# A graph attention kernel: the key transposes move to the front of VectorE's step

### What is the reference?

```python
Q = (node_features @ Wq.T + bq).reshape(-1, NUM_HEADS, HEAD_DIM)
K = (node_features @ Wk.T + bk).reshape(-1, NUM_HEADS, HEAD_DIM)
V = (node_features @ Wv.T + bv).reshape(-1, NUM_HEADS, HEAD_DIM)
scores = jnp.einsum('ehd,egd->ehg', Q[src], K[tgt]) * scale
attn = jax.nn.softmax(scores, axis=-1)
msg = jnp.einsum('ehg,egd->ehd', attn, V[tgt]).reshape(-1, HIDDEN_DIM)
msg = msg + edge_emb[edge_types]
out_e = msg @ Wo.T + bo
messages = jax.ops.segment_sum(out_e, src, num_segments=N_NODES)
```

### What does the change do?

In each step of VectorE the transpose of the keys of quad q+4 is moved from behind `tops` to the front of the step. All operations, buffers and waits stay as they are.

```diff
                     for k in range(16):
                         q = i * 16 + k
+                        if not (last and k >= 12):
+                            keys(q + 4, (k + 4) % RING, k % 2, i * 2 + (k + 4) // RING + 1)
                         if not (last and k == 15):
                             weights(q + 1, (k + 1) % 2)
                         if not (last and k >= 14):
                             tops(q + 2, k % 2)
-                        if not (last and k >= 12):
-                            keys(q + 4, (k + 4) % RING, k % 2, i * 2 + (k + 4) // RING + 1)
                         if k % 4 == 1 and not (last and k >= 9):
                             queries(i * 4 + (k + 7) // 4, ((k + 7) // 4) % 2)
```

### What did one profiled run look like?

The page is one execution under the profiler, slowest core; times in us unless marked ns, Lnnn a source line. Parts: engine busy times, 40 slices in busy tenths (PEclk is TensorE's granted clock), DMA queues, the critical chain, the costliest instruction groups (busy, mean ns, idle before and its releaser), DMA issues. The chain is left out here.

```text
span 10372.6 us, 205563 instructions
## 1 busy us (share of the span) xinstructions
PE 5684.2 (55%) x66314; PEld 4863.7 (47%) x66314; DVE 5553.1 (54%) x14353; ACT 4192.8 (40%) x11148; POOL 7118.9 (69%) x7462
## 2 busy tenths in 40 slices
PE   6754444443677777777766654444444544444443
PEld 4444444443676776666655543333333333333332
DVE  7865555564777777777765543333333333333333
ACT  1265555554788888888866630000000000000001
POOL 0077777777777777777765527777777577777775
PEclk6555555555889889988987765555555555555555
DMA  2232222221777766776788942222222222222222
GB/s 88 81 110 97 104 99 104 99 101 66 216 205 205 206 206 205 205 205 206 206 166 153 152 96 52 53 53 52 53 53 52 51 52 52 53 52 53 52 53 53
DMA packets 470357, 1145.96 MB, mean 110 GB/s; under 512 B 179895, under 2 KB 224019, under 8 KB 443557
## 3 DMA queue, kind: packets, MB, share of 16 engines
q0 software_dynamic: 357888, 873.78, 33.1%
q1 hardware_dynamic: 110024, 259.95, 6.9%
q10 hardware_dynamic: 1949, 4.33, 0.1%
HBM read 1100.92 MB, written 39.84 MB: 110 GB/s over the span
## 5 line engine op out<-in xcount | busy, mean ns | idle before, releaser
L1498 POOL DMA_INDIRECT arena<-h_tab,arena x3232 | 3060.0, 947 | 1059.7 <-issue 973.5
L1576 PE MATMUL psum<-arena 128*128 128x128 f32 x6464 | 1673.2, 441 | 2398.8 <-DMA arena<-h_tab,arena 1727.3
L1576 PEld LDWEIGHTS psum<-arena 128*128 128x128 f32 x6464 | 1439.3, 328 | 2632.8 <-issue 2632.8
L960 ACT ACTIVATE arena<-arena,sortbuf 128x256 f32<-128x256 f32 x4864 | 2002.5, 494 | 554.3 <-PE psum L1149 548.0
L646 POOL DMA_INDIRECT recs<-arena x1616 | 1585.2, 981 | 928.7 <-issue 495.8
L1544 DVE TENSOR_SCALAR arena<-iota,arena,keepbuf 128x128 f32<-128x128 f32 x3232 | 1115.8, 364 | 1668.8 <-PE psum L1576 1233.6
L1137 PE MATMUL psum<-arena 128*128 128x128 f32 x9728 | 1478.9, 316 | 713.5 <-DVE arena L1041 505.1
L1137 PEld LDWEIGHTS psum<-arena 128*128 128x128 f32 x9728 | 1382.1, 225 | 886.8 <-issue 706.1
L1508 ACT ACTIVATE arena<-keepbuf 128x8 int32 x404 | 84.1, 208 | 3980.3 <-PE psum L1576 3930.4
L940 POOL DMA_INDIRECT sortbuf<-kv_tab,sortbuf x1216 | 1158.5, 953 | 446.8 <-issue 340.8
L940 POOL DMA_INDIRECT keepbuf<-kv_tab,sortbuf x912 | 865.5, 949 | 293.7 <-issue 261.3
(11 more groups left out here) (267 smaller groups left out, 8241.2 us busy)
## 6 DMA issues: line engine op xcount, KB each, us to landing
arena<-r_row SPq DMA_DIRECT2D x101, 1024.0 KB
arena<-node_row SPq DMA_DIRECT2D x101, 1024.0 KB
arena<-h_tab,arena POOLq DMA_INDIRECT x3232, 2.5
recs<-arena POOLq DMA_INDIRECT x1616
sortbuf<-kv_tab,sortbuf POOLq DMA_INDIRECT x1216
keepbuf<-kv_tab,sortbuf POOLq DMA_INDIRECT x912
kv_tab<-arena SPq DMA_DIRECT2D x49, 256.0 KB, 2.0
q_tab<-arena SPq DMA_DIRECT2D x49, 128.0 KB, 1.9
```

The lines of the kernel that those rows point to most:

```text
L960: last = nc.scalar.activation(em[par][:, :, :, u, :], w4, ACT.Copy, scale=um[:, u:u + 1])
L1498: nc.gpsimd.indirect_dma_start(rows_in[t], None, h_tab[layer], bass.IndirectOffsetOnAxis(ap=idx[u][:, t % GE:t % GE + 1], axis=0)).then_in ...
L1576: nc.tensor.matmul(PS[t // GE][:, 0:P], ohw[t % 4], rows_in[t], start=t % GE == 0, stop=t % GE == GE - 1).then_inc(s_mm, 1)
```

### How long did it take before?

| | before |
|---|---|
| time, median of 3 runs | 10352.94 us (10336.9 to 10358.49) |
| the profiled execution | 10374.38 us, span 10372.6 us |
| busy share of the span: POOL, PE, DVE, ACT | 69%, 55%, 54%, 40% |
| attention, about 2480 to 6030 us of the span | 608 quads |
| key transpose (L1041), mean | 1.24 us |
| `weights`, from 4699.52 us, four instructions | 0.59, 0.35, 0.42, 0.45 us |
| `tops`, two instructions | 0.39, 0.42 us; the key transpose follows at 4702.12 us |
| scores of a quad (L1137), values of a quad (L1149) | 2.02 to 2.05 us, 1.10 to 1.18 us |

### What was predicted before the run?

It took GpSimd's gather issues, 5.3 us a quad, to bound most of the attention. A cost of 0 to 20 us in the first stretch and 25 us in the last 810 us summed to +35 us: 10,388 us, range 10,345 to 10,465.

### Faster or slower?

About level: a run takes 0.17% more time than it did.

The changed kernel took 10362.47 us (median of 17 runs) against 10346.05 us for the kernel before (17 runs): a ratio of 1.0017, 95% interval 1.0011 to 1.0023.

What follows compares the result with a forecast made beforehand.

Steps and rivals of the forecast that it cites:

- GpSimd's issues set the pace of the full batches: Most of the attention: GpSimd is the limit, 1.25 us an issue, 4.25 issues or 5.3 us a quad.
- Buffers come free up to 2.6 us later: After a landing: weights and tops stand between key transpose and scores, so buffers come free up to 2.6 us later.
- The spare time of 5.9 us absorbs most of that, cost 0 to 20 us: First stretch: one buffer had 5.9 us between values read and next gather, absorbing most delay; cost 0 to 20 us.
- The padded batches lose about 25 us: Last 810 us, about 115 quads: later scores cost up to 75 us; about a third taken, 25 us.
- a loop of four quads from values to values: Last 810 us: values, four issues, landing, transpose, scores, values four quads later; 2.6 us cost up to 0.65 us a quad.
- Sum +35 us, slower the likeliest (0.52): Whole kernel: +35 us, 10,388 us; chances faster 0.15, same 0.33, slower 0.52.
- A gain where VectorE is behind (the way to the other side): Padded stretch: scores skip the 1.24 us transpose wait, 115 quads gain about 0.35 us each, ending near 10,310 us; faster 0.15.

### Why was the prediction wrong?

The change costs 16 us by the medians (10362.47 against 10346.05 us). The main cause: scores now start behind weights and tops, values end 2.0 us later after their key transpose (29.5 against 27.5 us), and one ring buffer per batch comes free too late for GpSimd, which is the limit of the stage. In three traces with the change, GpSimd waited 9.2, 17.7 and 13.4 us before that buffer and quads 8 to 472 took 2489.1, 2500.7 and 2495.1 us; in three traces without it the waits were 0.5, 2.1 and 0.9 us and the stretch took 2476.8, 2477.1 and 2477.2 us. So of 18 us lost in the mean, 12 us are these waits.

The second part, 5 us, are gathers that take over 1 us to issue instead of 0.95 us: beyond 0.95 us they cost 10.1, 8.7 and 9.5 us without the change and 13.0, 15.6 and 15.0 us with it. Taken together the two close the account. The stretch less its waits and less this excess is 2466 to 2468 us in each of these six traces, and also with tops put directly behind the keys, before weights (2477.1 us with 5.4 us of waits and 5.8 us of excess), and with TensorE's loop unrolled by two (2488.1 us, 5.7 and 15.3 us). With tops directly behind the keys the loss was gone, about half of it through the waits and half through the slow gathers.

- **GpSimd's issues set the pace of the full batches: right.** It makes 1943 issues in 2440 us before the change, in every trace, and 1927 to 1934 after it. The lost time lies there, ahead of the padded batches.
- **Buffers come free up to 2.6 us later: right in kind, a little large.** The scores start 1.9 us later after the key transpose, the values end 2.0 us later.
- **The spare time of 5.9 us absorbs most of that, cost 0 to 20 us: the range nearly held, its ground did not.** I read the spare time from one refill of one buffer. The same buffer is refilled a second time in each batch, and there the median was only 2.2 us before, 0.8 us of which is the least that a real wait takes. The middle of this term, 10 us, was too small: the three stretches were 12 to 24 us longer, 18 us in the mean. The slow gathers were not in the prediction at all.
- **The padded batches lose about 25 us: the step that failed, and it made most of the sum.** They lost nothing. They took 786.8 and 759.4 us before and 760.7 and 759.6 us after. I drew a loop of four quads from values to values, let the added 2.6 us lengthen it (75 us over 115 quads) and took a third, because GpSimd waits for values in part of the steps. That supposes that scores start as soon as keys and tops allow. They do not. Over 5200 to 6000 us TensorE had 233 and 206 us of waits in the two traces before in which the profile shows nothing it waited for, and these waits end just after packets of instructions land. With the change they were 145 and 155 us, and the scores' waits for VectorE were 122 and 108 us instead of 38 and 55 us. The sum of both kinds is 271 and 261 us before, 267 and 263 us after. So the delay that I charged ran beside a wait that was there anyway. This is read from traces; no run removed these waits alone. Against the trace before that took as long, the circle of a quad shows the same: values end 38.0 us after the start of their transposes, where they ended after 37.0 us, and the transposes start 9.9 us after their last gather is issued instead of 11.1 us.
- **Sum +35 us, slower the likeliest (0.52): the sign was right, the size twice too large; the loss is 0.17%.** Two errors with opposite signs partly cancelled, which was luck: 18 us instead of 10 in the full batches, 0 instead of 25 in the padded ones. The forecast also started from the median of three runs, 10352.94 us, which is 7 us above that of all 17.
- **A gain where VectorE is behind (the way to the other side): partly there, and worth nothing.** ScalarE's waits for values over 2620 to 5120 us fell from 267.5 to 76.3 us, VectorE's waits for exponentials from 256.6 to 16.5 us. GpSimd, and neither of these two engines, set the pace there.

Why one buffer alone runs short was tested. TensorE's loop over batches jumps back between the values of the 15th quad and the scores five quads on, and in the kernel before the scores start a median 4.2 us after they could. Where the loop is entered or left without a jump, they start 0.1 us after they could. The Trainium skill, Runtime: NRT & Kernel Launch, section Instruction fetch mechanics, says that a taken branch out of the window of fetched pages stalls the engine until the target is fetched. The traces agree: there is a stall at this place in each of 28 batches of the kernel before and of the changed kernel, and in each of them a packet of the DMA queue of kind "instruction" lies in the idle time and the scores start a median 1.7 us after it has ended. In the padded batches of the kernel before this stall is 10.1 to 11.9 us long. With TensorE's loop unrolled by two, the stall vanished at every second edge (0.06 us), with it all GpSimd waits of those batches, and the kernel took 10346.79 us (against 10341.46 us, ratio 1.0006, 0.9997 to 1.0016).

What stays open: the slow gathers are 5 us of the 18 us, and no run was made for them alone. How much of the time in the padded batches TensorE's waits for instructions cost was not tested either; the unrolled loop, with three of the six stalls at the jump gone, took 749.9 us there instead of 760 us.

### What carries over to other kernels?

In a pipeline of several engines over a ring of buffers, moving one piece within an engine's step costs nothing only as long as every refill of every buffer keeps its spare time. Take the spare time of each slot over a whole loop body, not of one sample, and look first at the slot that follows a loop edge. Before a delay is charged to a loop, look whether the engine that would pass it on is waiting for something else anyway. When two dependences lead into one instruction (here keys and tops into scores), put their producers next to each other; and before a difference between two traces is explained, see whether a second trace of the same kernel has it.

### What did the runs show of the hardware?

- **TensorE's loop edge stalls it, while a packet of instructions is fetched.** In the idle time of the edge shown above, the view of the DMA queues over 4255.20 to 4259.60 us has this row (packets, MB, share):

```profile
q8 instruction: 2, 0.03, 4.3%
```

  In the first stretch of the kernel before, the stall was a median 4.2 us, with the DMA share at 0.70; in its padded batches, with the share at 0.88, the packet started only 7.3 to 9.5 us after TensorE had gone idle, where it was 0.7 to 2.4 us in the first stretch.
- **The stall brings a second cost.** In the windows view of the changed kernel around the edge shown above, TensorE is idle for 4.4 us and then works at a granted clock of 0.50, the 1.2 GHz level, while 16 score matmuls take 3.78 us instead of 2.05. It had this level already in the values ahead of the edge. It is busy all through and has the full 2.4 GHz level in the window from 4265.60 us on.

```profile
4253.50:4255.20 1.70, 1.61 (x63) 1.37 (x52) 1.30 (x7) 1.50 (x5) 1.18 (x2) 0.50 0.64 205
4255.20:4259.60 4.40, 0.00 (x0) 0.00 (x0) 3.32 (x7) 3.70 (x9) 3.49 (x4) 0.89 0.75 217
4259.60:4263.40 3.80, 3.75 (x20) 3.53 (x23) 0.00 (x0) 0.00 (x0) 2.89 (x4) 0.50 0.68 196
...
4265.60:4270.00 4.40, 4.40 (x95) 4.19 (x93) 3.20 (x6) 4.38 (x12) 2.95 (x4) 1.00 0.39 104
```

  The scores at the edge took over 3 us in 25 of 28 batches of this trace, and all 9.2 us of GpSimd waits before the eighth buffer fell into such batches. The kernel before has the same slow scores in 27 of 28 batches, but the spare time to hide nearly all of them. That the stall is the reason is seen with TensorE's loop unrolled by two: the scores were slow at 14 of the 14 edges that remained (mean granted clock 0.52) and at 2 of the 14 that were taken away (0.93). Slow scores also come elsewhere, in 59 of 424 other quads of this trace.
- **Some gathers took 1.0 to 1.2 us to issue instead of 0.95 us, and it depends on when they start.** In the first stretch of the kernel before, 63 of the 70 such gathers ran while VectorE worked on L1059, the multiplication of the exponentials by the reciprocal sums, and the other 7 while it worked on L1030, the comparison of edge types; of the other gathers a quarter ran beside L1059. What parts them is the moment: of the 66 gathers that started 0.04 to 0.24 us after an L1059 had started, 63 were slow, and of the 481 others that overlapped an L1059, none was. The Trainium skill, GPSIMD Engine Reference, section Specifications, says that GpSimd shares its SBUF interfaces with VectorE and contends with VectorE instructions that have two SBUF inputs. L1059 and L1030 have two. The traces agree with that, but show only that the two go together. With the change there were 97, 115 and 115 such gathers, with the order keys, tops, weights only 38: a reorder on VectorE also shifts how often gathers meet that moment.
